# Mix stage: first rows loaded ahead of the constant tables and weights, whose loads are spread over three engines' queues

## The diff under test

The rows of the first strip are the first loads that SyncE issues in the mix stage; five tables follow on its queue. ScalarE issues the loads of `dct_w`, two small tables and the small weights (taps, bias, rescale) before its own work; GpSimd issues the 12 loads of the large weights after its memset. Every group has a semaphore of its own. TensorE begins `dct` as soon as `dct_w` and the rows are there, and waits for the tables and large weights ahead of the first `c1`. ScalarE waits for `side_scale` only ahead of its first `left_scores`.

```diff
         with nc.Block() as block:
             @block.sync
             def _(sp):
-                for dst, src in ((ident, w["ident"]), (block_ones, w["block_ones"]), (ones16, w["ones16"]),
-                                 (eye16, w["eye16"]), (side, w["side"]), (head_side, w["head_side"]), 
-                                 (dct_w, w["dct_w"]), (idct_w, w["idct_w"])):
-                    sp.dma_start(dst[:], src).then_inc(consts_loaded, 16)
-                sp.wait_ge(wts_zeroed, 1)
-                for half in range(2):
-                    r = slice(half * C, (half + 1) * C)
-                    for i, name in enumerate(("c1a", "c2", "wv")):
-                        sp.dma_start(wts[r, i, r], w[name]).then_inc(weights_loaded, 16)
-                    for i, name in enumerate(("wq", "wk")):
-                        sp.dma_start(wqk[r, i, :], w[name]).then_inc(weights_loaded, 16)
-                    sp.dma_start(wp[r, :], w["proj"]).then_inc(weights_loaded, 16)
-                    sp.dma_start(tap_w[r, :], w["taps"]).then_inc(weights_loaded, 16)
-                    sp.dma_start(bias[r, :], w["proj_b"].rearrange("(c n) -> c n", n=1)).then_inc(weights_loaded, 16)
-                    for h in range(HEADS):
-                        sp.dma_start(rescale[half * C + h * DH:half * C + (h + 1) * DH, :],
-                                     w["rescale"][h:h + 1].partition_broadcast(DH)).then_inc(weights_loaded, 16)
...
                 load_y(0, 0)
+                for dst, src in ((idct_w, w["idct_w"]), (ident, w["ident"]), (ones16, w["ones16"]), (eye16, w["eye16"]),
+                                 (head_side, w["head_side"])):
+                    sp.dma_start(dst[:], src).then_inc(consts_loaded, 16)
                 for n in range(LAST + 3):
                     period(n)
...
             @block.gpsimd
             def _(pool):
                 nc.gpsimd.memset(wts[:], 0.0).then_inc(wts_zeroed, 1)
+                pool.wait_ge(wts_zeroed, 1)
+                for half in range(2):
+                    r = slice(half * C, (half + 1) * C)
+                    for i, name in enumerate(("c1a", "c2", "wv")):
+                        pool.dma_start(wts[r, i, r], w[name]).then_inc(weights_loaded, 16)
+                    for i, name in enumerate(("wq", "wk")):
+                        pool.dma_start(wqk[r, i, :], w[name]).then_inc(weights_loaded, 16)
+                    pool.dma_start(wp[r, :], w["proj"]).then_inc(weights_loaded, 16)
...
             @block.scalar
             def _(act):
+                act.dma_start(dct_w[:], w["dct_w"]).then_inc(dct_loaded, 16)
+                act.dma_start(block_ones[:], w["block_ones"]).then_inc(consts_loaded, 16)
+                act.dma_start(side[:], w["side"]).then_inc(consts_loaded, 16)
+                for half in range(2):
+                    r = slice(half * C, (half + 1) * C)
+                    act.dma_start(tap_w[r, :], w["taps"]).then_inc(small_loaded, 16)
+                    act.dma_start(bias[r, :], w["proj_b"].rearrange("(c n) -> c n", n=1)).then_inc(small_loaded, 16)
+                    for h in range(HEADS):
+                        act.dma_start(rescale[half * C + h * DH:half * C + (h + 1) * DH, :],
+                                      w["rescale"][h:h + 1].partition_broadcast(DH)).then_inc(small_loaded, 16)
                 act.wait_ge(h1_zeroed, 2)
-                act.wait_ge(h1_zeroed, 3)
...
                 def left_scores(n):
                     if not live(n, 0):
                         return
+                    if n == 0:
+                        act.wait_ge(h1_zeroed, 3)
...
                 dve.wait_ge(consts_loaded, CONSTS * 16)
-                dve.wait_ge(weights_loaded, WEIGHTS * 16)
+                dve.wait_ge(small_loaded, SMALL * 16)
                 nc.vector.tensor_scalar(side_scale[:], side[:], rescale[:, 0:1], None, ALU.mult).then_inc(h1_zeroed, 1)
...
             @block.tensor
             def _(pe):
-                pe.wait_ge(consts_loaded, CONSTS * 16)
-                pe.wait_ge(weights_loaded, WEIGHTS * 16)
+                pe.wait_ge(dct_loaded, 16)
...
                 def c1(n, j):
                     if not live(n, 0):
                         return
+                    if n == 0 and j == 0:
+                        pe.wait_ge(consts_loaded, CONSTS * 16)
+                        pe.wait_ge(weights_loaded, WEIGHTS * 16)
                     emptied(n, "dct", j)
```

More of the change, by code:

```diff
@@ L320, in mix_phase @@
         out = sb("out", [P, 2, 2, K, C])
+        dct_loaded = sem("dct_loaded")
         consts_loaded = sem("consts_loaded")
@@ L324, in mix_phase @@
         weights_loaded = sem("weights_loaded")
+        small_loaded = sem("small_loaded")
         h1_zeroed = sem("h1_zeroed")
@@ L356, in mix_phase @@
         z_stored = sem("z_stored")
-        CONSTS = 8
-        WEIGHTS = 2 * (3 + 2 + 1 + 2 + HEADS)
+        CONSTS = 7
+        WEIGHTS, SMALL = 2 * (3 + 2 + 1), 2 * (2 + HEADS)
         tiles_in = [sum(0 <= m - lag < LAST for m in range(n) for lag in RING_LAG) for n in range(LAST + 3)]
```

## The computation

```python
x_dct = jnp.einsum('bchw,kw->bchk', x_in, MW)
x_dct = jnp.einsum('bchw,kh->bckw', x_dct, MH)
q, k, v = _l2norm(split(x_tri @ Wq)), _l2norm(split(x_tri @ Wk)), split(x_tri @ Wv)
attn = softmax(jnp.einsum('bnhdm,bnhem->bnhde', q, k) * rescale)
x2 = merge_heads(attn @ v) @ proj_w + proj_b           # x_low
h1 = gelu(conv3x3_depthwise(gelu(conv1x1(x_dct, c1a_w)), c1b_w))
x_conv = h1 + x_dct
x_high = gelu(conv1x1(x_conv, c2_w)) + x_conv
x_out = coef * x_low + (1.0 - coef) * x_high + x_dct
x_out = idct(idct(x_out, IW), IH)
x = x + layer(_gn(x))
```

## Baseline

| | |
|---|---|
| measured, median of 3 runs | 4174.05 us (4170.26 to 4188.77) |
| the profiled execution's own time | 4172.93 us |
| its span in the trace | 4171.1 us |
| TensorE busy (matmul) | 3597.1 us, 86% |
| VectorE, ScalarE, GpSimd busy | 2816.4, 2181.2, 1691.1 us |
| mean granted TensorE clock | 0.917 of full speed |
| last barrier of the forward stage passed | 559.8 us from the start |
| first product of the mix stage | 584.6 us |

### Profiler output for the unedited kernel

One profiled execution on the slowest core, in us unless ns is written; L12 is line 12 of the kernel. 1 busy time (PEld: TensorE's weight loads), 2 busy tenths in 40 slices (PEclk: granted clock), 3 DMA queues, 4 the chain that ended last, 5 costly groups with the idle time before them and its releaser, 6 DMA issues. The chain is left out here.

```text
span 4171.1 us, 120304 instructions
## 1 busy us (share of the span) xinstructions
PE 3597.1 (86%) x53552; PEld 2235.2 (54%) x53552; DVE 2816.4 (68%) x3190; ACT 2181.2 (52%) x3470; POOL 1691.1 (41%) x1157
## 2 busy tenths in 40 slices
PE   4889868888888988888888888888888888689998
PEld 2444435565666656666666556665666556433333
DVE  6676427777777677766777676777777677456666
ACT  0111125666666666666666666666666666422232
POOL 1000003555555555555555555555555555500000
PEclk9999977899998999989998998999998989799999
DMA  7787332222222222222222222222222222199999
GB/s 274 252 308 256 147 92 50 48 58 58 58 58 59 58 58 63 54 58 51 64 56 62 58 58 58 60 58 58 64 56 55 64 52 58 32 369 404 404 404 362
DMA packets 764316, 512.58 MB, mean 123 GB/s; under 512 B 612144, under 2 KB 614320, under 8 KB 761776
## 3 DMA queue, kind: packets, MB, share of 16 engines
q1 hardware_dynamic: 711600, 370.89, 30.1%
q0 software_dynamic: 17408, 67.11, 4.7%
q10 hardware_dynamic: 34816, 67.12, 4.2%
HBM read 303.19 MB, written 201.85 MB: 121 GB/s over the span
## 5 line engine op out<-in xcount | busy, mean ns | idle before, releaser
L693 DVE SCALAR_TENSOR_TENSOR psum<-m_h,m_tap_w,psum 128x1024 f32<-128x1024 f32 x1024 | 1320.4, 1289 | 33.7
L492 POOL TENSOR_TENSOR m_hi<-m_hi,m_xc 128x1024 f32<-128x1024 f32 x128 | 373.3, 2916 | 651.4 <-ACT m_hi L545 651.4
L498 POOL TENSOR_TENSOR m_sq<-m_qk 128x512 f32<-128x512 f32 x256 | 266.6, 1041 | 666.0 <-ACT m_qk L575 666.0
L1054 PE MATMUL psum<-i_z_sb,i_idct_h 128*128 128x512 f32 x1024 | 456.7, 600 | 57.1 <-DMA i_z_sb<-z_dram 57.0
L267 PE MATMUL psum<-f_x_sb,f_dct_s 128*128 128x512 f32 x1024 | 451.8, 605 | 0.0
L575 ACT ACTIVATE m_qk<-psum 128x512 f32<-128x512 f32 x512 | 307.3, 600 | 182.5 <-PE psum L829 182.5
L808 PEld LDWEIGHTS psum<-m_dct_w,m_y_st 128*128 128x128 f32 x2560 | 296.7, 195 | 153.0 <-issue 153.0
L808 PE MATMUL psum<-m_dct_w,m_y_st 128*128 128x128 f32 x2560 | 307.0, 280 | 80.3 <-ACT m_v L545 49.3
L829 PEld LDWEIGHTS psum<-m_wqk,m_xd 64*128 64x128 f32 x4096 | 262.4, 195 | 201.3 <-ACT m_qk L575 144.8
L929 PE MATMUL psum<-m_xd,m_wts 64*64 64x512 f32 x1024 | 190.9, 814 | 200.4 <-ACT m_hi L545 196.8
L1054 PEld LDWEIGHTS psum<-i_z_sb,i_idct_h 128*128 128x128 f32 x1024 | 190.3, 190 | 323.4 <-issue 321.7
(11 more groups left out here) (83 smaller groups left out, 5596.1 us busy)
## 6 DMA issues: line engine op xcount, KB each, us to landing
m_y_st<-y_dram SPq DMA_DIRECT2D x256, 320.0 KB, 4.7
f_x_sb<-x POOLq DMA_DIRECT2D x64, 1024.0 KB, 9.2
y_dram<-f_y_sb SPq DMA_DIRECT2D x128, 512.0 KB, 5.0
z_dram<-m_out SPq DMA_DIRECT2D x256, 256.0 KB, 4.0
i_z_sb<-z_dram SPq DMA_DIRECT2D x256, 256.0 KB, 10.6
i_x_sb<-x SPq DMA_DIRECT2D x128, 512.0 KB, 12.5
result<-i_o_sb ACTq DMA_DIRECT2D x128, 512.0 KB, 7.6
m_coef<-coef SPq DMA_DIRECT2D x32, 512.0 KB, 6.5
```

The source lines that it names most:

```text
L492: nc.gpsimd.tensor_tensor(part, part, xc[:, rows], ALU.add).then_inc(u_done, 1)
L693: nc.vector.scalar_tensor_tensor(out=conv_acc, in0=rows, scalar=tap_w[:, t:t + 1], in1=conv_acc, op0=ALU.mult, op1=ALU.add).then_inc(tap_s ...
L1054: last = nc.tensor.matmul(psum[:, 2 * (n % 4) + q, :], idct_h[:, k, m * P:(m + 1) * P], z_sb[:, slot, k, q, :], start=(k == 0), stop=(k == 1))
```

## Forecast, written ahead of the run

TensorE's wait at the mix stage's start, with 17.83 us of issuing ahead of the first rows, was taken to set the end; 17.8 us less 0 to 4, likely 17, off 4174.05 gave 4157 us, range 4148 to 4168.

## On the chip

Faster: a run takes 0.53% less time than it did.

The changed kernel took 4150.75 us (median of 7 runs, 4142.35 to 4153.50) against 4170.26 us (median of 7, 4161.28 to 4188.77) for the kernel before in the same comparison: ratio 0.9947, 95% interval 0.9929 to 0.9964, that is 15 to 30 us less.

The account below looks back on a forecast made before the run.

Parts of the forecast that it names:

- a change within 0.5%: Whole kernel: the time stays within 0.5% of before, forecast as 0.4% faster; chance 0.79.
- 17.8 us less 0 to 4, likely 17: Head of the mix stage: 17.83 us of issuing saved, less 0 to 4 us possibly lost, likely 17 us gained.
- 6.85 us from the first issue of the rows to the first product: Start of the mix stage: this distance stays as before, so the first product comes at 566.8 us.
- The two new waits: Before first c1: ScalarE's 15 loads cost a microsecond at most; GpSimd's 12 cost 0 to 3.5 us.
- the way to a slower kernel: Mix stage start: GpSimd's twelve loads land one by one, 119 us, time about 4260 us; slower had chance 0.04.
- a higher clock after the shorter standstill: After the mix stage's initial wait: a higher granted clock, one possible source of gain beyond 17.8 us; no size given.
- the scatter of the runs: Whole kernel: runs from 4170 to 4189 us, the other possible source of gain beyond 17.8 us.

## Afterwards

### Why the prediction was right, and where its terms were off

**The main cause.** The time fell because the first strip's rows no longer wait behind 32 other loads on SyncE's queue. Before, those loads took 17.83 us to issue while TensorE stood still; the first product of the mix stage (dct) came 24.68 us after the barrier at the stage's start and the first convolution (c1) after 32.60. Changed, they came after 8.37 and 15.84 us: the way to c1 is 16.76 us shorter, and everything behind only shifts. With the forecast of 4157 us in a range of 4148 to 4168, 4150.75 us were measured (ratio 0.9947, 0.9929 to 0.9964, or 15 to 30 us); a second comparison of the same two kernels gave 4154.54 against 4170.66 us (0.9962, 0.9944 to 0.9979, or 9 to 23 us). Both intervals hold 16.8. The prediction gave 0.79 to a change within 0.5%; the two ratios, 0.53% and 0.38% faster, lie on either side of that line. That the first median lies below 4157 is in part the base: the forecast took 17 us off 4174.05 us, a median of three runs, where seven gave 4170.26.

**The sum: 17.8 us less 0 to 4, likely 17.** The stretch from the barrier to the first c1 (the head) gave 17.83 - 1.52 + 0.45 = 16.76 us. The first correction was not foreseen: the prediction carried over 6.85 us from the first issue of the rows to the first product, and it became 8.37 (8.01 in a second trace of the changed kernel). Before, the other loads had gone out by then; changed, they run beside the rows. Over these 6.85 us the 16 DMA engines were busy 0.85 of the time and moved 191 GB/s; over the 8.37 us they were busy 0.99 of it and moved 228 GB/s. So up to the first product the head now is mostly transfer; with the tables and weights behind the rows on one queue the first product came after 7.58 us, 0.8 us sooner than in the changed kernel. The four row loads took 4.19 us to issue instead of 3.58, and small loads landed later too, in the list of loads of the kernel before and then of the changed one (size, median us to landing):

```profile
m_dct_w<-dct_w SPq DMA_DIRECT2D x1, 128.0 KB, 2.3
...
m_rescale<-rescale SPq DMA_DIRECT2D x8, 0.1 KB, 1.5
...
m_wts<-c1a SPq DMA_DIRECT2D x2, 16.0 KB, 2.1
```

```profile
m_rescale<-rescale ACTq DMA_DIRECT2D x8, 0.1 KB, 3.9
...
m_wts<-c1a POOLq DMA_DIRECT2D x2, 16.0 KB, 3.9
```

The second correction is the first dct, 6.70 us instead of 7.15; from the first product to c1 the granted clock was 0.72 instead of 0.68.

**What issuing is worth.** The Trainium skill, page "DMA: Bandwidth & Descriptors", section "Issuing engines are not separate DMA queues", says that loads from several engines run on the same 16 DMA engines and interleave, and that issuing from several engines saves only the issuing time, "usually small relative to the DMA itself". The first half agrees with the landing times above. The second does not hold for this head of many small loads: the issues of the 32 loads added up to 17.83 us, while one of them landed 1.5 to 2.3 us after its issue, by the medians of the list.

**The two new waits.** ScalarE was forecast to be done with its 15 loads about when the first dct tile is full, and it was: with the barrier at 557.35 all were issued by 565.56 and its first copy, for which it waited on TensorE, began at 567.86. GpSimd's 12 loads were feared to land up to 9.2 us after issue, and c1 to start 3.5 us late for it; they were issued at about 0.52 us each (not 0.72), the last at 563.77, and landed after about 4 us, well ahead of c1 at 573.19. Loads that land one after the other at 9.9 us each, the way to a slower kernel, did not occur.

**Which part does it.** With the rows first but all loads on SyncE's queue, c1 came 20.75 us after the barrier, having waited 6.08 us for the last large weight, and the kernel took 4159.78 us against 4172.46. With the loads on three queues but the rows last on theirs and TensorE waiting for everything, c1 came after 18.74 us, and the kernel took 4157.85. The order alone gives 11.9 and the spreading alone 13.9 of the 16.8 us; the gains overlap and do not add. These are distances in one trace of each: the two times, with runs that scatter over 22 and 30 us, do not rank the parts.

**What lies beyond 16.8 us.** The profiled executions differ by 26.1 us, of which 2.55 lie in the forward stage, whose code is the same, and 7.33 in the mix stage behind the first c1. The first is luck of that execution, and the second did not come again. The prediction had named, for a gain beyond 17.8 us, a higher clock after the shorter standstill or the scatter of the runs. The second is shown: a second trace of the same changed kernel had its head at 15.69 us and still spanned 4169.9 us, because the distance from the start of strip 0 to that of strip 63 was 2965.20 us instead of 2940.65 (2948.48 before). Over the runs, the kernel before took 4156.09 us at a mean granted clock of 0.920 and 4187.50 at 0.913.

**What stays open.** With 24 extra products on TensorE during the standstill and the loads left as before, the time fell from 4172.46 to 4160.03 us (ratio 0.9968, 0.9948 to 0.9987), of which the trace shows only 2.45 us up to strip 1 and 4.4 us over the mix stage (3090.88 against 3095.29). The runs' clocks lean the same way: the ten had a mean granted clock of 0.9216 against 0.9165 in the 25 of the kernel before. The filling itself (0.89 over 26.02 us up to the first product instead of 0.50 over 24.68) makes about half of that, by an estimate from these figures; where the other half lies, the one trace does not show. In the changed kernel a filling of 5 products gave nothing that could be measured (4154.79 against 4154.54, seven runs each). So a lasting effect of the standstill on the clock is not shown for the change, and for the filling of the kernel before the cause of the 12 us stays open.

### What to carry to other kernels

Where a stage begins with a standstill, count the loads ahead of the one that ends it: here about 0.4 to 0.6 us of issue each added up to 17.83 us before a byte of the awaited rows moved, and either the order or other queues took most of it out. Do both only for what remains: the order alone then waits for what was put last, 6.08 us here. A gain of 17 us in a kernel whose executions scatter over some 30 is best read from distances in the trace (barrier to first product), and a second profile of the same kernel shows which part of a difference recurs.

### What the runs showed of the hardware that was not expected

- A strip of the mix stage takes 45, 47 or 53 us, in all kernels, as the granted TensorE clock averages 0.96, 0.89 or 0.81 over it, although the same 806 products belong to each (39.8, 42.1 and 46.2 us of busy TensorE); in the kernel before 25 of 63 strips were at 0.96, 21 at 0.89 and 3 at 0.81, the rest at other means. Whether the clock falls first or a late engine lets TensorE wait first is not shown. Some long strips recur (the one from strip 54 to 55 took over 49 us in all seven traces), others come in one trace of a kernel and not in the next.
- In a standstill the clock is at half (0.50, 1.2 GHz), and the first products after it run at that level (0.50 over the first two c1 behind a wait of 6.08 us): the first dct took 6.70 to 7.25 us after a standstill and 4.63 to 4.70 us when other products had run right before it. The Trainium skill, "TensorE: Matmul & The Clock Gate", section "Part 1: The HAM clock gate", says: "the default state is throttled, and activity releases the throttle"; this agrees.
- GpSimd issued loads of 16 KB at 0.52 to 0.55 us each, most of them in less time than SyncE's usual 0.60 for the same pieces.
